# Reordering VectorE's work between two layers of an eight-core Trainium2 kernel

**Profiler page.** The page is one execution under the profiler, slowest core; times in us unless marked ns, Lnnn a source line. Parts: engine busy times, 40 slices in busy tenths (PEclk is TensorE's granted clock), DMA queues, the critical chain, the costliest instruction groups (busy, mean ns, idle before and its releaser), DMA issues.

```text
span 2099.9 us, 24481 instructions; the slowest of 8 cores (2095.2 to 2099.9 us)
## 1 busy us (share of the span) xinstructions
PE 1871.5 (89%) x8656; PEld 842.8 (40%) x8656; DVE 1102.8 (53%) x1469; ACT 176.0 (8%) x281; POOL 107.5 (5%) x198
## 2 busy tenths in 40 slices
PE   2379999999999999989299999999999999999930
PEld 0134444444444444434144444444444444444410
DVE  1333555555555555658836883223236666432398
ACT  0000000000000000000000101000001010000100
POOL 1200000000000000100000000000000000000000
PEclk9889999999999999999699999999999999999965
DMA  9997666666666666966706444544527878644144
GB/s 163 175 185 142 133 132 141 134 140 140 126 127 132 131 133 132 186 174 159 212 11 123 99 93 90 103 93 89 102 55 163 193 159 189 140 83 77 27 155 165
DMA packets 119401, 273.39 MB, mean 130 GB/s; under 512 B 12400, under 2 KB 61808, under 8 KB 106864
## 3 DMA queue, kind: packets, MB, share of 16 engines
q0 software_dynamic: 27936, 154.22, 43.7%
q1 hardware_dynamic: 63696, 92.43, 14.0%
q10 hardware_dynamic: 27648, 25.18, 3.5%
HBM read 367.27 MB, written 58.72 MB: 203 GB/s over the span
## 4 chain that ended last, share of the span: by engine, by line
PE 82%; DVE 7%; DMA 7%; issue 3%; POOL 0%; ACT 0%; DVEq 0%; ACTq 0%; POOLq 0%
PE pm L389 79%; DMA wt<-w 3%; DVE ovA L582 2%; DMA X<-xk 2%; DMA ovA<-mask 2%; PE pm L399 1%; DVE X L520 1%; DVE tmp L516 1%; PE ph L337 1%; DVE bs L434 1%; DVE S L480 0%; DVE stg L467 0%; PE pstB L323 0%; PE pstA L321 0%; PE plog L343 0%
## 5 line engine op out<-in xcount | busy, mean ns | idle before, releaser
L389 PE MATMUL pm<-X,wt 128*128 128x512 bf16 x8192 | 1810.0, 381 | 97.0 <-DVE wt L445 58.4
L389 PEld LDWEIGHTS pm<-X,wt 128*128 128x128 bf16 x8192 | 803.4, 98 | 1081.1 <-issue 130.7
L467 DVE SCALAR_TENSOR_TENSOR stg<-pm,bat,ovB 128x512 bf16<-128x512 f32 x128 | 96.1, 751 | 385.7 <-PE pm L389 379.8
L686 ACT ACTIVATE sq<-stg 128x512 f32<-128x512 bf16 x192 | 121.0, 630 | 1342.9 <-DVE stg L467 941.7
L488 DVE TENSOR_TENSOR S<-S,sq 128x512 f32<-128x512 f32 x248 | 171.8, 693 | 24.5 <-issue 3.1
L471 DVE SCALAR_TENSOR_TENSOR stg<-pm,bft,X 128x512 bf16<-128x512 f32 x64 | 48.1, 751 | 206.7 <-PE pm L399 200.2
L434 DVE TENSOR_REDUCE bs<-ovA 128x2 f32<-128x2048 bf16 x64 | 143.4, 2278 | 18.4 <-DMA ovA<-mask 18.4
L480 DVE TENSOR_TENSOR S<-S,stg 128x512 f32<-128x512 f32 x186 | 128.8, 693 | 33.2 <-DVE stg L467 21.4
L471 DVE SCALAR_TENSOR_TENSOR X<-pm,bft,X 128x512 bf16<-128x512 f32 x64 | 48.1, 751 | 184.0 <-PE pm L399 184.0
L583 DVE TENSOR_TENSOR ovA<-ovA,nmr 128x512 f32<-128x512 f32 x128 | 88.7, 693 | 14.8 <-DVE ovA L582 1.8
L220 POOL DMA_DIRECT2D wt<-wb x64 | 33.8, 528 | 1018.5 <-PE pm L399 887.6
(11 more groups left out here) (47 smaller groups left out, 174.4 us busy)
## 6 DMA issues: line engine op xcount, KB each, us to landing
wt<-wb POOLq DMA_DIRECT2D x64, 1056.0 KB, 9.1
ovA<-mask POOLq DMA_DIRECT2D x64, 512.0 KB, 8.7
wt<-w POOLq DMA_DIRECT2D x32, 1024.0 KB, 15.2
ovB<-xr SPq DMA_DIRECT2D x128, 256.0 KB, 8.8
out<-ovA SPq DMA_DIRECT2D x128, 256.0 KB, 2.9
X<-xk POOLq DMA_DIRECT2D x32, 512.0 KB, 42.3
rdr<-stg ACTq DMA_DIRECT2D x128, 128.0 KB, 8.9
X<-rdr SPq DMA_DIRECT2D x32, 512.0 KB, 10.2
```

What stands on the lines that cost most here:

```text
L389: mm = t.matmul(bank[:, :], w[:, kt * 128:(kt + 1) * 128], xt(tc, kt), start=(kt == 0), stop=(ph == 0 and kt == KT - 1))
L467: v.scalar_tensor_tensor(dst, bank[:, :], bat[:, n:n + 1], xres[i % NXR], ALU.add, ALU.add).then_inc(s_evict, 1)
L686: sc.activation(sq[i % NSQ][:, :], src, AF.Square).then_inc(s_sq, 1)
```

**Starting point.**

| | us |
|---|---|
| time, median of 3 (range) | 2101.98 (2100.1 to 2127.93) |
| the profiled execution | 2101.44, its span 2099.9 |
| TensorE matmul busy | 1871.5 (89%) |
| VectorE busy | 1102.8 (53%) |
| ScalarE, GpSimd busy | 176.0 (8%), 107.5 (5%) |
| chain of waits: matmuls L389 | 79% of the span |
| chain of waits: VectorE, all lines | 7% |
| mean granted TensorE clock | 0.958 |

**Task.**

```python
def layernorm(x, eps=1e-5):
    m = mean(x, -1); v = var(x, -1)
    return (x - m) / sqrt(v + eps)

# layer 0, block-sparse
bm  = mask.reshape(Nb, 32, Kb, 32).sum(axis=(1, 3)) > 0
w   = (weight.reshape(Nb, 32, Kb, 32) * bm[:, None, :, None]).reshape(N, K)
x   = layernorm(x + einsum('bsk,nk->bsn', x, w) + bias)

# layer 1, dense plus routed low-rank (E = 8 experts, R = 16, top 2)
probs = softmax(xf @ Wr.T)
topk_p, topk_i = top_k(probs, 2);  topk_p /= sum(topk_p)
w    = zeros((T, E)).at[t, topk_i].add(topk_p)
h    = einsum('ti,eri->ter', xf, A)
lora = einsum('ter,te,eor->to', h, w, Bm) * 2.0
x    = layernorm(xf + xf @ Wb.T + bias + lora)
```

**Patch.** In phase 0, `mask_tile` becomes `sum_mask` and `clear_weights`, called at different units, with two buffers `q`. The last eight units of phase 0 alternate chunks 2 and 3. Normalising is spread at two pieces for each unit (before, three), the second half of chunk 1 comes behind units 129 to 132, and `moments(1)` goes behind unit 125. The by-token and expand matmuls move, for chunks 0 and 1, to later points of unit 129 and 130 (133 and 134), with the low-rank additions of both units after the second. The low-rank products of chunks 2 and 3 with their routing move from units 193 and 194 to units 166 and 173 (indices 165 and 172). The statistics matmuls are issued in the middle of their unit.

```diff
--- before.py
+++ after.py
@@ -42,7 +42,8 @@
 
     u = [(0, n, tc) for tc in range(4) for n in range(GRP)]
     u += [(0, n, tc) for n in range(GRP, KT - GRP) for tc in range(4)]
-    u += [(0, n, tc) for tc in range(4) for n in range(KT - GRP, KT)]
+    u += [(0, n, tc) for tc in (0, 1) for n in range(KT - GRP, KT)]
+    u += [(0, n, tc) for n in range(KT - GRP, KT) for tc in (2, 3)]
     u += [(1, n, tc) for tc in (0, 1) for n in range(GRP)]
     u += [(1, n, tc) for n in range(GRP, KT) for tc in (0, 1)]
     u += [(2, n, tc) for n in range(KT - GRP) for tc in (2, 3)]
@@ -53,6 +54,19 @@
 UNITS = make_units()
 NO_OF = {u: i + 1 for i, u in enumerate(UNITS)}
 L1_UNITS = 128
+STATS_AT = (117, 121, 135, 144, 195, 212, 253)
+SUM_AT = {4 * n - 4: n for n in range(GRP, KT - GRP)}
+SUM_AT.update({107: KT - 4, 109: KT - 3, 111: KT - 2, 113: KT - 1})
+CLEAR_AT = {4 * n - 2: n for n in range(GRP, KT - GRP)}
+CLEAR_AT.update({108: KT - 4, 110: KT - 3, 112: KT - 2, 114: KT - 1})
+LOW_RANK_AT = {165: 2, 172: 3}
+NORM_AT = {}
+for _p in range(16):
+    NORM_AT.setdefault(118 + _p // 2, []).append((0, _p))
+    NORM_AT.setdefault(136 + _p // 2, []).append((2, _p))
+    NORM_AT.setdefault(145 + _p // 2, []).append((3, _p))
+for _p in range(4):
+    NORM_AT.setdefault(126 + _p // 2, []).append((1, _p))
 L2A_END = 192
 NUNITS = len(UNITS)
 
@@ -130,7 +144,7 @@
         bft = sbuf("bft", [128, KT], F32)
         wrt = sbuf("wrt", [128, KT * E + 24], BF16)
         bs = sbuf("bs", [128, 4], F32)
-        q = sbuf("q", [128, 4], F32)
+        q = [sbuf(f"q{i}", [128, 4], F32) for i in range(2)]
         m1 = sbuf("m1", [128, 4], F32)
         dlt = sbuf("dlt", [128, 4 * E], F32)
         exr = sbuf("exr", [128, 4 * E], F32)
@@ -277,9 +291,10 @@
                     sy.wait_ge(s_evict, i - NXR + 1)
                 sy.dma_start(xres[i % NXR], xr[n, tc, :, :]
                              ).then_inc(s_xres[i % NXR], 16)
-                for c in range(3):
+                for c in range(2):
                     if i + 1 - NXR == NO_OF[(0, KT - 1, c)]:
                         reload(c)
+            reload(2)
             reload(3)
 
             for k in range(64 + 64):
@@ -365,17 +380,24 @@
                                   start=True, stop=True)
                 mm.then_inc(s_wexp, 1)
 
+            def lora(i):
+
+                ph, n, tc = UNITS[i]
+                w = wt[tile_no(ph, n) % NW]
+                t.matmul(pm[i % NB][:, :], w[:, KT * 128:(KT + 1) * 128],
+                         g_t[:, tc * TW:(tc + 1) * TW],
+                         start=False, stop=True).then_inc(s_unit, 1)
+
+            routed = None
             for i, (ph, n, tc) in enumerate(UNITS):
                 slot = tile_no(ph, n) % NW
                 w = wt[slot]
-                first = ph > 0 and n == 0
                 if ph == 1 and n == 0:
                     low_rank(tc)
-                if (ph, n, tc) == (2, 0, 2):
-                    low_rank(2)
-                    t.wait_ge(s_lgc, 3)
-                if (ph, n, tc) == (2, 0, 3):
-                    low_rank(3)
+                    routed = (tc, i)
+                if i in LOW_RANK_AT:
+                    low_rank(LOW_RANK_AT[i])
+                    routed = (LOW_RANK_AT[i], i)
                 if ph == 0:
                     t.wait_ge(s_wm, n + 1)
                 else:
@@ -389,32 +411,25 @@
                     mm = t.matmul(bank[:, :], w[:, kt * 128:(kt + 1) * 128],
                                   xt(tc, kt), start=(kt == 0),
                                   stop=(ph == 0 and kt == KT - 1))
-                    if first and kt == 5:
-                        by_token(tc)
-                    if first and kt == 28:
-                        expand(tc)
-                if ph > 0:
-                    if first:
+                    if routed and i == routed[1] and kt == 16:
+                        by_token(routed[0])
+                    if routed and i == routed[1] + 1 and kt == 8:
+                        expand(routed[0])
+                    if kt == 16 and i + 1 in STATS_AT:
+                        k = STATS_AT.index(i + 1)
+                        stats(k, k % 4)
+                if ph == 0:
+                    mm.then_inc(s_unit, 1)
+                elif ph == 1 and n == 0:
+                    pass
+                elif ph == 1 and n == 1 and routed[1] == i - 1:
+                    t.wait_ge(s_g, tc + 1)
+                    lora(i - 1)
+                    lora(i)
+                else:
+                    if (ph, n) == (2, 0):
                         t.wait_ge(s_g, tc + 1)
-                    mm = t.matmul(bank[:, :], w[:, KT * 128:(KT + 1) * 128],
-                                  g_t[:, tc * TW:(tc + 1) * TW],
-                                  start=False, stop=True)
-                mm.then_inc(s_unit, 1)
-                no = i + 1
-                if no == 117:
-                    stats(0, 0)
-                if no == 122:
-                    stats(1, 1)
-                if no == 135:
-                    stats(2, 2)
-                if no == 144:
-                    stats(3, 3)
-                if no == 195:
-                    stats(4, 0)
-                if no == 212:
-                    stats(5, 1)
-                if no == 253:
-                    stats(6, 2)
+                    lora(i)
             stats(7, 3)
 
         @block.vector
@@ -426,7 +441,7 @@
                 vn[0] += 1
                 v.wait_ge(s_v, vn[0])
 
-            def mask_tile(n):
+            def sum_mask(n):
 
                 for h in range(2):
@@ -436,13 +451,18 @@
                         mstg[h].rearrange("p (b e) -> p b e", e=1024),
                         AX, ALU.add).then_inc(s_mred, 1)
                 v.wait_ge(s_mred, 2 * n + 2)
-                step(v.tensor_scalar(q[:, :], bs[:, :], 0.0, None, ALU.is_gt))
+                step(v.tensor_scalar(q[n % 2][:, :], bs[:, :], 0.0, None,
+                                     ALU.is_gt))
+
+            def clear_weights(n):
+
                 slot = n % NW
                 v.wait_ge(s_w[slot], 16 * (n // NW + 1))
                 w = wt[slot][:, 0:KT * 128].rearrange("p (k m) -> p k m", m=128)
                 for b in range(4):
                     wsl = w[:, :, b * 32:(b + 1) * 32]
-                    mm = v.tensor_scalar(wsl, wsl, q[:, b:b + 1], None, ALU.mult)
+                    mm = v.tensor_scalar(wsl, wsl, q[n % 2][:, b:b + 1], None,
+                                         ALU.mult)
                     if b < 3:
                         mm.then_inc(s_v, 1)
                         vn[0] += 1
@@ -590,42 +610,42 @@
             for i, (ph, n, tc) in enumerate(UNITS):
                 no = i + 1
                 if ph == 0 and tc == 0 and n < GRP:
-                    mask_tile(n)
-                if ph > 0 and n == 0:
-                    if ph == 1 and tc == 0:
-                        normalise(1, 14)
-                        normalise(1, 15)
-                    copy_logits(tc)
-                    route(tc)
-                    weigh(tc)
+                    sum_mask(n)
+                    clear_weights(n)
+
+                if ph == 1 and n == 0 and tc == 0:
+                    for p in (4, 5, 6):
+                        normalise(1, p)
+                    copy_logits(0)
+                    normalise(1, 7)
+                    route(0)
+                    weigh(0)
+                if ph == 1 and n == 0 and tc == 1:
+                    copy_logits(1)
+                    route(1)
+                    weigh(1)
+                if i in LOW_RANK_AT:
+                    copy_logits(LOW_RANK_AT[i])
+                    route(LOW_RANK_AT[i])
+                    weigh(LOW_RANK_AT[i])
                 evict(i)
-
-                if no <= 4 * (KT - GRP) - 2 and no >= 14 and (no + 2) % 4 == 0 \
-                        and (no + 2) // 4 < KT - GRP:
-                    mask_tile((no + 2) // 4)
-                if no in (108, 110, 112, 114):
-                    mask_tile(KT - GRP + (no - 108) // 2)
-
-                if no == 117:
-                    moments(0)
-                if 118 <= no <= 123:
-                    for p in range(3 * (no - 118), min(16, 3 * (no - 117))):
-                        normalise(0, p)
-                if no == 123:
+                if no in SUM_AT:
+                    sum_mask(SUM_AT[no])
+                if no in CLEAR_AT:
+                    clear_weights(CLEAR_AT[no])
+
+                if no in STATS_AT and STATS_AT.index(no) in (0, 2, 3):
+                    moments(STATS_AT.index(no))
+                if no == 125:
+                    for q_ in NORM_AT[no]:
+                        normalise(*q_)
                     moments(1)
-                if 124 <= no <= 128:
-                    for p in range(3 * (no - 124), min(14, 3 * (no - 123))):
-                        normalise(1, p)
-                if no == 135:
-                    moments(2)
```

(24 more changed lines are left out.)

**Predicted.** VectorE was taken to set the pace around the change. 2102 - 29 (unit 133 earlier) - 3.4 (low-rank waits) - 0.5 (routing waits) + 1 (slow resumes) = about 2070 us; predicted 2069 us, 8 in 10 between 2057 and 2085.

**Effect.** Faster: a run takes 1.2% less time than it did.

| | before | after |
|---|---|---|
| time, median, us | 2101.93 | 2076.8 |
| ratio, 95% interval | | 0.9879 (0.9865 to 0.9894) |
| the profiled execution: span of the slowest core, us | 2099.9 | 2075.1 |
| spans of all cores, us | 2095.2 to 2099.9 | 2065.7 to 2075.1 |
| mean granted TensorE clock, slowest core | 0.958 | 0.964 |

The kernel is 25.1 us (1.2%) faster. The medians above are of all executions, and some of those fall in a second, slower state, so the ratio, and every time of the changed kernel and its variants from here on, is of the undisturbed executions alone: 2076.66 us here, and 2075.42 us against 2101.36 us when the changed kernel was measured once more beside the kernel before.

What follows compares the result with a forecast made beforehand.

Steps and rivals of the forecast that it cites:

- The main cause of the gain: Between the layers: VectorE sets the pace; earlier sums and chunk 1's later pieces start unit 133's weights 29 us sooner.
- Moving the low-rank products of chunks 2 and 3: Second pass: the products cost the same elsewhere and only their waits go, 3.4 us.
- half a microsecond more: Up to unit 133: shorter routing waits gain 0.5 us on top of the 29 us.
- The tail behind unit 256: End of the kernel: the second pass and VectorE's tail stay as they were.
- 29 and 0.5 gained, 1 lost: Up to unit 133: 29 us from its earlier start, 0.5 us from routing waits, perhaps 1 us lost leaving waits slowly.
- the stop for tile 31: Load starts near 873 us, lands near 892 us; waits of 8.39 and 1.5 us go, unit 117's eviction moves to about 909.
- perhaps 1 us: TensorE's waits between the layers: coming out of them slowly costs perhaps 1 us, from 23 matmuls in 6.48 us.
- The other side: Two new stops pull the granted clock down for long, earlier sums stall evictions in the crowded start: near 2115 us.

**Why the prediction was right in its mechanism and 8 us short.**

The forecast was 2069 us, a gain of 32 to 33 us; measured were 2076.8 us, a gain of 25.1 us.

**The main cause of the gain was predicted.** VectorE sets the pace between the layers, and two things let TensorE work beside it. First, the mask sums come ahead of the clearings, so the load of the last weight tile (tile 31) is issued at 875.7 instead of 882.7 us and TensorE's stop for it falls from 8.4 to 2.0 us; VectorE's chain starts earlier by that, and it lasts to the end. With the sums alone put back the kernel took 2083.88 us, 7.2 to 8.5 us more (8.2 us on the median core, counted from the start of unit 4). Second, half of chunk 1's normalising comes behind units 129 to 132, so these units run beside it: TensorE's stop before the by-token matmuls falls from 38.9 to 12.1 us, with 9.6 us of new stops in chunk 1's low-rank product. With those pieces alone put back the stop was 34.0 us and the time 2084.79 us, 8.1 to 9.4 us more (9.0 us on the median core). Each was undone alone, so the counts need not add up; some 17 of the 25 us stand on these two.

**The smaller parts.** Moving the low-rank products of chunks 2 and 3 was put at 3.4 us, three waits of 1.2, 1.1 and 1.1 us. With the last two of these back the stretch from chunk 1's logits to the last statistics grew by 2.6 us. The whole stretch is 4.8 us shorter than before; the three waits and a fourth of 1.1 us, for the weighed product of chunk 1, make 4.5. The forecast's "half a microsecond more" from shorter routing waits was too little. The by-token matmuls also come after 17 matmuls of unit 129 and not after 6, so 11 of them (2.4 us at full clock) are done before the stop. From the by-token matmuls to the logits of chunk 1 the kernel with all pieces in front needs 37.3 us, before it was 40.8; this was not tried alone. The tail behind unit 256 was said to stay and did: 86.7 and 86.6 us.

**Where the forecast was short.** Up to unit 133 it expected 28.5 us (29 and 0.5 gained, 1 lost); measured were 20.7. The slowest core of the changed kernel lets this be followed. It started 2.0 us later than the slowest core before, which no step of the forecast is to blame for. Beyond that, the eviction of unit 117 came 3.2 us late (914.2 us, not 909), the copy of the logits another 0.8 us (1020.0, not 1014), and unit 133 another 3.1 us (1071.1, not 1062). Behind unit 133 the gain was 1.4 us larger than forecast, and that this hid part of the shortfall is luck.

**The 3.2 us: the stop for tile 31 did not go.** The forecast let the load start when unit 112 ends and land about when TensorE wants it. Two things stood in between. In program order the load comes behind that of mask 31, whose buffer is free only when the second half of mask 30 is summed: it went out at 875.7 us, an estimated 2 us after the end of unit 112 (from the end of unit 115 at 894.5 us, less three units of 6.92 us each). And it landed at 894.5 us, just when TensorE had finished unit 115, but its blocks had still to be cleared, 1.7 us on VectorE, which the forecast left out. That is the stop of 2.0 us. Behind it 49 matmuls took 12.42 us on this core, 10.7 us at full clock. In two profiles of the changed kernel 15 of 16 cores stopped for 0.6 to 2.8 us. On the sixteenth the load took 17.5 us to the clearing (18.0 to 19.3 on the other cores of its profile), no stop for it and no slow matmul behind it shows, and the statistics matmuls of chunk 0 began 2.7 us earlier than on the median core and 3.7 us earlier than on the latest (786.4, 789.1 and 790.1 us from unit 4). So this miss weighs as much as the next.

**The 3.1 us: what it costs TensorE to come out of a long stop.** The forecast took "perhaps 1 us" for it. It had read one resume (23 matmuls in 6.48 us instead of 4.98) and left that price as it was, while the one long stop became two. The granted clock was 0.50 behind each: the by-token matmuls and 24 behind them took 9.1 us instead of 6.2, chunk 1's logits 3.55 instead of 1.91. And this is not TensorE's loss alone: VectorE has eight pieces left behind the eviction of unit 129, which waits for these matmuls, so the slow clock delays VectorE's chain, which delays chunk 1's product. With matmuls of no use filling both stops, at a clock of 1.00, the kernel took 2071.78 us, 3.6 to 4.9 us less, and 4.5 to 4.7 us less between the by-token matmuls and chunk 1's logits. So the term measures 4.5 to 4.7 us and not 1. On the slowest core only 3.1 us of it show against the forecast's times, which had 1.8 us to spare in this stretch (48 us from the copy of the logits to unit 133; with the fillers 46.2 us, without them 51.1).

**A smaller miss.** The statistics matmuls of chunk 1, put into the middle of unit 121, were not looked at: they wait 2.73 us for sums that VectorE, now behind with its pieces, does late, and VectorE then waits 2.40 us for unit 121. With them two units later the by-token matmuls came 1.7 us earlier and the last statistics 0.9 us.

The other side that the forecast named, two new stops that pull the clock down and evictions that stall at the start (2115 us), came true in its first half alone, with these 4.5 to 4.7 us: unit 4 began at 116.2 us on the median core before and at 116.6 us after.

**What to carry to other kernels.**

When one engine sets the pace through a stretch, look for work of the other that needs only part of its result, and put the rest of that result behind it: here eight pieces behind four units gave about 9 us with no work removed. Then price each stop that remains with the work behind it at the lower clock, and follow that delay through the other engine: two stops of 12.1 and 9.6 us cost 4.5 to 4.7 us beyond their length. When a load is moved ahead so that it lands in time, count what has still to be done to it after landing (1.7 us of clearing here), and everything that stands before it in its queue. A head start won before a stop need not last: 1.7 us ahead became 0.9 us.

**What the runs showed of the hardware.**

- Short stops can lower the clock too, but not always. After stops of about 2 us for tile 31 the next 49 matmuls took 12.42 us on some cores and 10.73 us on others, and the length did not decide it (2.00 us gave 12.42, 2.41 us gave 10.73). Behind the 12.42 the granted clock read 0.50. After 2.73 us before the statistics two pairs took 1.74 and 1.91 us instead of 1.02; on one core, after 2.75 us, they took 1.10 and 1.02. The Trainium skill, "TensorE: Matmul & The Clock Gate", section "What's actually happening", calls the number of slow matmuls variable from run to run, and this agrees: the same kernel gave both on its cores and in its two profiles.
- Behind a long stop the 24 matmuls that take 5.34 us at full clock took 7.06 to 7.78 us after 12.1 us, 6.83 to 8.24 us after 14.8 us and 6.76 to 8.26 us after 34.0 us (eight cores or more each). A longer stop did not reliably cost more behind it.
- 90 matmuls that nothing needs made the kernel 3.6 to 4.9 us faster.
